# An attention and FFN layer in full f32 by split operands on 8 Trainium2 cores: how two banks are opened, when the key mixes of three blocks and a column copy run, and which transposes come first at the fold

## The chip, the cores and the metric

One Trainium2 chip (trn2), all 8 cores, two dies of four. Each core runs the same program on 2 of the 16 sequences, with no traffic between cores. The metric is the device time of the slowest core in microseconds. The engines of a core are TensorE (PE), VectorE (DVE), ScalarE (ACT), GpSimd (POOL) and SyncE (SP, which issues the DMAs); they run their own instruction lists and meet only at semaphores.

## The reference

Input x has shape (16, 1024, 512), in f32.

```python
qkv = x @ Wqkv.T + bqkv
q, k = rmsnorm(q, gq), rmsnorm(k, gk)          # over the whole width of 512
q, k = apply_rope(q), apply_rope(k)            # 16 heads of 32
qf, kf = relu(q), relu(k)
vk  = einsum('bhlp,bhld->bhpd', [v, 1], kf)    # sums over the sequence
res = einsum('bhpd,bhld->bhlp', vk, qf)
attn = res[..., :-1] / (res[..., -1:] + 1e-6)
y = layernorm(x + rmsnorm(attn @ Wout.T + bout, gout))
y_prev = y shifted by one token (zeros ahead of the first)
yr, yk = mu_r * y + (1 - mu_r) * y_prev, mu_k * y + (1 - mu_k) * y_prev
u = square(relu(yk @ W_k.T))
out = layernorm(y + sigmoid(yr @ W_r.T) * (u @ W_v.T))
```

## The kernel before, in words

A core has 2048 tokens: 16 tiles of 128 (`TILES`), 8 per sequence (`TB`), and for the FFN 8 blocks of two tiles (`BLOCKS`, `BT`). Every large product is made of three passes with operands split into a high and a low half of type f32r: high x high (L396), high x low (L398), low x high (L399). ScalarE writes the high halves by a copy, VectorE (for the receptance mixes GpSimd) the low halves by a subtraction.

The work is laid out by hand in slots, `for s in range(...)`, one list per engine. Slots 0 to 15 make k, q, v of a tile and add its kv product. At slots 9 (`TB + 1`) and 16 the kv sums of a sequence are folded into the output weights: `fold_transposes`, `take_transposes`, `sums_broadcast`, `fold_product` (L472), `fold_high`, `fold_low`. Attention's output runs 9 slots behind (`attn_tile(s)`), its tail (`tail_tile`: o_norm, residual, statistics, y_write) 10, and y's transposition 12 (`Y_LAG`). From slot 16 (`MIX_START`) on the FFN runs, two slots per block b: in the first the key products (`key_product`, L493) and the receptance product of the first tile, in the second the value products (`value_product`). The attention's last tile falls in slot 24, the first of block 4; from slot 25 on `attn_tile(s)` is None, and block 5 begins at slot 26.

The opening: TensorE runs four full-width matmuls on ones (L532), then opens bank psum_k[0] with the key bias, a matmul of one row of `ones` and `bias_row` in plain f32 (`bias_begins`, L388), runs four fillers into psum_t (L538), then k_product(0); behind its first three passes it opens psum_k[1] (`meanwhile`). Its weights come by DMA, and each of the four chunks needs ScalarE's copy (L624) and VectorE's low half (L937).

The y tiles: VectorE transposes a tile in 32 by 32 squares into the one buffer `y_blocks` (`y_transpose`, L1045), SyncE sends it to DRAM by four DMAs (`y_leave`, L309), and `y_return` (L323) brings it back by four per tile into yT, for both tiles of a block. `y_transpose` waits until the four of the tile before have left:

```python
dve.wait_ge(a_yw, t + 1)
need(dve, y_out, 16 * GROUPS * t)
```

The mixes of a block: for each of four chunks of the key (i = 0 to 3) and of the receptance (i = 4 to 7) ScalarE scales y_prev (`before_part`, L753), VectorE adds y times mu (`mixed`, L1065). `mixed_high` (L765, ScalarE) writes two chunks at a time, `mixed_low` the low half: VectorE for the key (L1072), GpSimd for the receptance (L1339). All mixes of block b + 1 belong to the second slot of block b, except that mixed_high(b, 2) and (b, 3) and GpSimd's mixed_low come in the first slot of block b. `before_part(b, 0)` waits for y's return and for `p_c`, the column copy `token_before(b)` (L1317, L1319) by which GpSimd takes the last token of the block before. In the second slot VectorE's list is: o_norm, q_low and q_denominator, h_stats, q_scale, y_transpose, mixed 0 and 1, gated, mixed 2 and 3, mixed_low 0 and 1, mixed 4 to 7, z_stats (without attention, gated comes after mixed_low).

## Time and profile before

| | us |
|---|---|
| three runs | 367.57, 387.05, 386.92 |
| their median | 386.92 |
| the profiled execution | 367.2 |
| span of its slowest core (core 2) | 365.4 |
| spans of its other cores | 362.0 to 364.5 |
| mean granted TensorE clock of its cores | 0.992 to 0.995 |

What lies between the span and the time is 1.8 us of start and end. Times are counted from the first instruction of a core. "Idle before <-releaser", in brackets behind a row, is the time in which that engine had nothing to do just ahead of the row, and the engine and line that ended it. A row that begins with a stretch (A:B) has its length, then the busy us and the instructions of PE, PEld (weight loads), DVE, ACT and POOL, the granted TensorE clock as a share, and DMA share and GB/s. Matmuls are pipelined, so a row's own duration is longer than the distance to the next row.

### The profile page before, as it was taken

To read this page: it belongs to the slowest core of one execution; us is meant where nothing else is said; L and a number is where in the kernel's file an instruction comes from. 1 tells how busy PE (TensorE), PEld (TensorE's weight loads), DVE (VectorE), ACT (ScalarE), POOL (GpSimd) and SP (SyncE) were. 2 spreads that over 40 slices of the span, in tenths; PEclk is the share of its full clock that TensorE was granted. 3 is DMA by queue.
4 is the path that set the end of the run, shared out by engine and by line. 5 is a ranking of instruction groups with operands and counts; after the bars stand their busy time and mean duration, and the time that the engine had idled before them with its cause. 6 is when DMAs were issued, how large, how long until landed. Compare 5 with 4: busy or idle time off the path is not lost.

```text
span 365.4 us, 6449 instructions; the slowest of 8 cores (362.0 to 365.4 us)
## 1 busy us (share of the span) xinstructions
PE 351.1 (96%) x2164; PEld 285.6 (78%) x2164; DVE 269.3 (74%) x454; ACT 226.3 (62%) x461; POOL 189.2 (52%) x293
## 2 busy tenths in 40 slices
PE   8999999999999999999999999999999998979983
PEld 4688787888777888888768897888988877868973
DVE  2357856655689889887799999999999656483744
ACT  4465765557664656655778495776857656456651
POOL 1025554544406676557763468487594845225353
PEclk9999999999999999999999999999999999989999
DMA  6996201011102221136605151433514425141011
GB/s 185 312 293 163 57 30 30 31 29 57 59 1 59 57 60 48 39 80 145 184 1 96 39 114 39 118 88 89 117 49 121 91 69 105 57 78 58 12 57 57
DMA packets 54947, 30.84 MB, mean 84 GB/s; under 512 B 35585, under 2 KB 44417, under 8 KB 54914
## 3 DMA queue, kind: packets, MB, share of 16 engines
q1 hardware_dynamic: 54914, 30.43, 31.4%
q8 instruction: 17, 0.28, 0.3%
q14 instruction: 16, 0.13, 0.1%
HBM read 22.03 MB, written 8.39 MB: 83 GB/s over the span
## 4 chain that ended last, share of the span: by engine, by line
PE 47%; DVE 19%; POOL 10%; issue 10%; ACT 9%; DMA 2%; SPq 1%; ACTq 0%; DVEq 0%; POOLq 0%
DVE area L1065 5%; PE psum_k L396 4%; PE psum_k L398 4%; PE psum_k L399 4%; PE psum_v L396 4%; PE psum_q L396 4%; PE psum_q L398 4%; PE psum_q L399 4%; PE psum_v L398 3%; PE psum_v L399 3%; DVE stats L1033 2%; PE psum_o L396 2%; PE psum_o L399 2%; PE psum_o L398 2%; DMA y_mid<-y_blocks 2%
## 5 line engine op out<-in xcount | busy, mean ns | idle before, releaser
L1241 POOL TENSOR_TENSOR area<-area 128x256 f32<-128x256 f32 x32 | 24.1, 775 | 52.6 <-DVE area L967 52.6
L396 PE MATMUL psum_q<-wa_hi,key_hi 128*128 128x256 f32 x128 | 37.6, 294 | 2.9 <-DVE wa_lo L1072 2.9
L398 PE MATMUL psum_q<-wa_lo,key_hi 128*128 128x256 f32 x128 | 36.9, 288 | 0.0
L396 PE MATMUL psum_v<-wa_hi,area_r 128*128 128x512 f32 (+1 forms) x92 | 36.9, 401 | 0.0
L399 PE MATMUL psum_q<-wa_hi,key_lo 128*128 128x256 f32 x128 | 36.8, 288 | 0.0
L1065 DVE SCALAR_TENSOR_TENSOR area<-area,mu 128x256 f32<-128x256 f32 x64 | 34.1, 588 | 3.1 <-ACT area L753 3.1
L1333 POOL TENSOR_TENSOR area<-area,y 128x512 f32<-128x512 f32 x15 | 22.4, 1491 | 26.1 <-DVE area L1084 26.1
L398 PE MATMUL psum_v<-wa_lo,area_r 128*128 128x512 f32 (+1 forms) x92 | 35.5, 386 | 0.0
L399 PE MATMUL psum_v<-wa_hi,area_r 128*128 128x512 f32 (+1 forms) x92 | 35.4, 385 | 0.0
L765 ACT ACTIVATE wa_hi<-area 128x512 fp32r<-128x512 f32 x32 | 19.6, 625 | 23.7 <-DVE area L1065 23.7
L1241 POOL TENSOR_TENSOR q_ring<-area 128x256 f32<-128x256 f32 x32 | 23.8, 765 | 15.7 <-DVE area L967 15.7
L1298 POOL TENSOR_SCALAR var_eps<-mean_var 128x1 f32<-128x1 f32 x32 | 10.7, 334 | 40.9 <-DVE mean_var L1035 38.3
L1293 POOL TENSOR_TENSOR h_sum<-h_sum,x_res 128x512 f32<-128x512 f32 x16 | 23.8, 1489 | 11.5 <-DVE h_sum L1028 11.5
L1077 DVE TENSOR_TENSOR area_r<-area,area_r 128x512 fp32r<-128x512 f32 x16 | 19.1, 1193 | 13.8 <-ACT area L776 13.7
L753 ACT ACTIVATE area<-area,mu_rest 128x256 f32<-128x256 f32 x56 | 24.5, 497 | 7.1 <-POOL area L1319 4.3
L396 PEld LDWEIGHTS psum_q<-wa_hi,key_hi 128*128 128x128 f32 x128 | 25.2, 197 | 4.3 <-issue 3.3
L946 DVE TENSOR_TENSOR area_r<-area,area_r 128x512 fp32r<-128x512 f32 x16 | 12.2, 762 | 21.0 <-ACT area_r L619 21.0
L396 PE MATMUL psum_k<-wa_hi 128*128 128x512 f32 x64 | 25.2, 393 | 2.5 <-POOL wa_lo L1339 2.5
L396 PE MATMUL psum_o<-fold_hi,qT_hi 128*128 128x512 f32 x64 | 25.9, 405 | 1.1 <-ACT psum_o L636 1.0
L396 PE MATMUL psum_k<-wa_hi,area_r 128*128 128x512 f32 x64 | 26.6, 416 | 0.0
L398 PE MATMUL psum_k<-wa_lo,area_r 128*128 128x512 f32 x64 | 26.2, 409 | 0.0
L399 PE MATMUL psum_k<-wa_hi,area_r 128*128 128x512 f32 x64 | 26.1, 408 | 0.0
(176 smaller groups left out, 1066.2 us busy)
## 6 DMA issues: line engine op xcount, KB each, us to landing
area<-x_T SPq DMA_DIRECT2D x16, 256.0 KB, 2.9
x_res<-x SPq DMA_DIRECT2D x16, 256.0 KB, 2.8
y_mid<-y_blocks SPq DMA_DIRECT2D x64, 64.0 KB
area<-y_mid SPq DMA_DIRECT2D x64, 64.0 KB, 2.8
out<-area SPq DMA_DIRECT2D x15, 256.0 KB, 2.0
y<-w_kqv SPq DMA_DIRECT2D x8, 256.0 KB, 6.9
y<-w_ffn SPq DMA_DIRECT2D x6, 256.0 KB, 8.8
q_ring<-w_kqv SPq DMA_DIRECT2D x4, 256.0 KB, 8.5
```

Source lines behind the costliest of these rows:

```text
L396: nc.tensor.matmul(psum, lhs_hi(c), rhs_hi(c), start=(c == 0 and not onto), stop=False, skip_group_check=onto)
L398: nc.tensor.matmul(psum, lhs_hi(c), rhs_lo(c), start=False, stop=False, skip_group_check=onto)
L399: last = nc.tensor.matmul(psum, lhs_lo(c), rhs_hi(c), start=False, stop=(c == KC - 1), skip_group_check=onto)
L753: nc.scalar.activation((mix_k, mix_r)[i // KC][:, c], yT[:, b % 2, c, 0:BLK], ACT.Copy, scale=mu_rest[:, 1 - i // KC, c:c + 1]).then_inc(a ...
L765: nc.scalar.activation(hi[:, c:c + 2], mix[:, c:c + 2], ACT.Copy).then_inc(a_m, 1)
L946: nc.vector.tensor_tensor(xT_lo[:, s % 2], xT_in[:, s % 2], f32(xT_hi[:, s % 2]), ALU.subtract) \
L1065: nc.vector.scalar_tensor_tensor(out=mix, in0=y_part, scalar=mu[:, 1 - i // KC, c:c + 1], in1=rest, op0=ALU.mult, op1=ALU.add).then_inc(d_ ...
L1077: nc.vector.tensor_tensor(uT_lo[:, 2 * i:2 * i + 2], act_u[:, i], f32(uT_hi[:, 2 * i:2 * i + 2]), ALU.subtract).then_inc(d_ul, 1)
L1241: last = nc.gpsimd.tensor_tensor(parts[0][:, :, side], parts[1][:, :, side], parts[2][:, :, 1 - side], ALU.add)
L1293: nc.gpsimd.tensor_tensor(h_sum[:, n % 2, :], h_sum[:, n % 2, :], x_res[:, n % 2, :], ALU.add) \
L1298: nc.gpsimd.tensor_scalar(var_eps[:, place, n:n + 1], mean_var[:, place, n, 1:2], LN_EPS, None, ALU.add).then_inc(eps_added, 1)
L1333: nc.gpsimd.tensor_tensor(z[:, t % 2, :], z[:, t % 2, :], y[:, t % Y_RING, :], ALU.add).then_inc(p_z, 1)
```

## The change

Four edits. (1) The two banks of the key product are opened by full-width passes: the bias row is split by ScalarE and VectorE into a high and a low half in the first row of two zeroed tiles (in the room of fold_hi and fold_lo), and both are multiplied by a 128-row stationary of ones. Both openings stand ahead of k_product(0), with five fillers before and two behind. (2) `key_mix_ahead(b)` is true for blocks 5, 6 and 7: their before_part and mixed 0 to 3 move into the first slot of the block before, mixed_high 2 and 3 to the end of the second. (3) `token_before(b + 1)` moves from the second slot to the first. (4) At slot 16 the kv transposes come ahead of the query's on TensorE, and their copy ahead of q_high and o_squares on ScalarE. The columns of the diff are moved left by four.

```diff
     bias_row = cut([P, D])[0:1]
+    row_hi, row_lo = fold_hi[:, 0], fold_lo[:, 0]
...
     ones_set, consts_set, t_begun = sem("ones_set"), sem("consts_set"), sem("t_begun")
-    row_in = sem("row_in")
+    row_in, zeros_set, a_row, d_row = (sem(n) for n in ("row_in", "zeros_set", "a_row", "d_row"))
...
         return within(s - ATTN_LAG - 1, TILES)
+    def key_mix_ahead(b):
+        return b < BLOCKS and attn_tile(MIX_START + 2 * b - 1) is None
...
         def bias_begins(psum):
-            nc.tensor.matmul(psum[:, :], ones[0:1, :], bias_row, start=True, stop=False, skip_group_check=True)
-        def product(psum, lhs_hi, lhs_lo, rhs_hi, rhs_lo, ready=None, onto=False, meanwhile=None):
+            for part, row in enumerate((row_hi, row_lo)):
+                nc.tensor.matmul(psum[:, :], ones_r[:, 0:P], row, start=(part == 0), stop=False,
+                                 skip_group_check=True)
+        def product(psum, lhs_hi, lhs_lo, rhs_hi, rhs_lo, ready=None, onto=False):
...
                                         skip_group_check=onto)
-                if meanwhile and c == 0:
-                    meanwhile()
             return last
...
                            lambda c: wa_hi[:, w, c], lambda c: wa_lo[:, w, c],
-                           (lambda c: (d_w[w], c + 1)) if s == 0 else None, onto=True,
-                           meanwhile=(lambda: bias_begins(psum_k[1])) if s == 0 and w == WK else None)
+                           (lambda c: (d_w[w], c + 1)) if s == 0 else None, onto=True)
...
         last.then_inc(t_begun, 1)
-        pe.wait_ge(row_in, 16)
-        bias_begins(psum_k[0])
-        for _ in range(4):
+        for _ in range(5):
+            nc.tensor.matmul(psum_t[:, :], ones_r[:, 0:P], ones_r[:, :], start=True, stop=True)
+        pe.wait_ge(d_row, 1)
+        for psum in psum_k:
+            bias_begins(psum)
+        for _ in range(2):
             nc.tensor.matmul(psum_t[:, :], ones_r[:, 0:P], ones_r[:, :], start=True, stop=True)
...
             if s == MIX_START:
+                fold_transposes(1)
                 q_transposes(n)
-                fold_transposes(1)
                 sums_broadcast(1)
...
         nc.scalar.activation(inv_std[:, 0, 0:1], half[:, 0:1], ACT.Sigmoid)
+        act.wait_ge(zeros_set, 1)
+        act.wait_ge(row_in, 16)
+        nc.scalar.activation(row_hi[0:1], bias_row, ACT.Copy).then_inc(a_row, 1)
         x_high(0)
...
             if s == MIX_START:
+                take_transposes(1)
+                q_high(n)
                 o_squares(m)
-                q_high(n)
-                take_transposes(1)
                 mixed_high(0, 0)
...
                     o_bias(n)
-                mixed_high(b, 2)
-                mixed_high(b, 3)
-                z_write(BT * b - 2)
-                key_act(b, 0)
-                key_act(b, 1)
-                if n is not None:
+                if not key_mix_ahead(b):
+                    mixed_high(b, 2)
+                    mixed_high(b, 3)
+                if n is None:
+                    key_act(b, 0)
+                    z_write(BT * b - 2)
+                    key_act(b, 1)
+                else:
+                    z_write(BT * b - 2)
+                    key_act(b, 0)
+                    key_act(b, 1)
                     o_squares(n)
+                if key_mix_ahead(b + 1):
+                    for i in range(KC):
+                        before_part(b + 1, i)
                 if attn_tile(s + 1) is None:
...
                     q_high(n)
-                if b + 1 < BLOCKS:
+                if b + 1 < BLOCKS and not key_mix_ahead(b + 1):
                     for i in range(KC):
...
                 gate_of(BT * b + 1)
+                if key_mix_ahead(b + 1):
+                    mixed_high(b + 1, 2)
+                    mixed_high(b + 1, 3)
                 if n is not None:
...
+        dve.wait_ge(a_row, 1)
+        nc.vector.tensor_tensor(row_lo[0:1], bias_row, f32(row_hi[0:1]), ALU.subtract).then_inc(d_row, 1)
         x_low(0)
...
                 z_stats(BT * b - 1)
+                if key_mix_ahead(b + 1):
+                    for i in range(KC):
+                        mixed(b + 1, i)
                 if s - Y_LAG < TILES:
...
                     y_transpose(s - Y_LAG)
-                if b + 1 < BLOCKS:
+                if b + 1 < BLOCKS and not key_mix_ahead(b + 1):
                     mixed(b + 1, 0)
...
                     gated(BT * b)
-                if b + 1 < BLOCKS:
+                if b + 1 < BLOCKS and not key_mix_ahead(b + 1):
                     mixed(b + 1, 2)
...
         pool.memset(half[:, 1:2], -0.5)
-        pool.memset(f32(ones_r[:, :]), 1.0)
-        pool.memset(ones[:, :], 1.0).then_inc(ones_set, 1)
+        pool.memset(f32(ones_r[:, :]), 1.0).then_inc(ones_set, 1)
+        pool.memset(f32(row_hi), 0.0)
+        pool.memset(f32(row_lo), 0.0).then_inc(zeros_set, 1)
+        pool.memset(ones[:, :], 1.0)
         pool.memset(v_ext[:, :, :, DH:EW], 1.0)
...
                     residual(m)
+                if b + 1 < BLOCKS:
+                    token_before(b + 1)
                 z_residual(BT * b - 1)
...
                     o_rms(m)
-                if b + 1 < BLOCKS:
-                    token_before(b + 1)
+                if b == 0:
+                    token_before(1)
 ```

## Rows read from the trace of the kernel before

**Rows 1.** Spans and granted clocks of the cores.

```profile
core 2: 365.4 us, clock 0.995
...
core 4: 362.1 us, clock 0.993
```

**Rows 2.** Waits of PE: who, for whom, us in total, times, longest.

```profile
PE psum_q L396 <- DVE wa_lo L1072: 2.9, 4, 1.9
...
PE psum_o L396 <- ACT psum_o L636: 1.0, 1, 1.0
```

**Rows 3.** PE in order of time, core 2, opening: start, us, engine, line, operation.

```profile
8.79 2.07 PE L388 MATMUL psum_k<-area,ones 1*128 1x512 f32 x2
...
15.65 0.63 PE L399 MATMUL psum_k<-wa_hi,area_r 128*128 128x512 f32 x1
16.08 0.63 PE L396 MATMUL psum_k<-wa_hi,area_r 128*128 128x512 f32 x1
...
16.82 0.39 PE L399 MATMUL psum_k<-wa_hi,area_r 128*128 128x512 f32 x1
...
18.43 0.39 PE L396 MATMUL psum_q<-wa_hi,area_r 128*128 128x512 f32 x1
```

**Rows 4.** The same of core 4.

```profile
8.75 1.12 PE L388 MATMUL psum_k<-area,ones 1*128 1x512 f32 x2
...
14.70 0.39 PE L396 MATMUL psum_q<-wa_hi,area_r 128*128 128x512 f32 x1
```

**Rows 5.** The other engines in the opening, in order of time, core 2.

```profile
0.78 0.52 POOL L1343 MEMSET ones_r<- 128x512 f32 x1
...
4.31 0.63 ACT L619 ACTIVATE area_r<-area 128x512 fp32r<-128x512 f32 x1 [2.09 <-DMA area<-x_T]
...
10.10 0.69 DVE L937 TENSOR_TENSOR wa_lo<-y,wa_hi 128x512 fp32r<-128x512 f32 x1 [0.45 <-ACT wa_hi L624]
...
10.71 0.68 DVE L946 TENSOR_TENSOR area_r<-area,area_r 128x512 fp32r<-128x512 f32 x1
```

**Rows 6.** Fold and block 1 in time; last row: busy per engine in a stretch.

```profile
183.65 1.10 PE L472 MATMUL psum_k<-wo,kvT 128*128 128x512 f32 x2 [0.44 <-ACT kvT L725]
...
225.78 0.19 POOL L1319 COPY area<-area 128x4 f32<-128x4 f32 x1
...
226.05 1.71 ACT L753 ACTIVATE area<-area,mu_rest 128x256 f32<-128x256 f32 x4 [2.71 <-POOL area L1319]
...
229.20:252.40 23.20, 23.20 (x129) 20.02 (x130) 22.23 (x39) 16.23 (x33) 16.27 (x24) 1.00 0.37 93
```

**Rows 7.** VectorE in the late blocks, in order of time.

```profile
277.54 1.90 DVE L1065 SCALAR_TENSOR_TENSOR area<-area,mu 128x256 f32<-128x256 f32 x2
...
291.94 0.69 DVE L1045 STREAM_TRANSPOSE y_blocks<-y 128x512 f32<-128x512 f32 x1
...
298.21 0.71 DVE L1045 STREAM_TRANSPOSE y_blocks<-y 128x512 f32<-128x512 f32 x1 [1.46 <-DMA y_mid<-y_blocks]
298.85 1.63 DVE L1065 SCALAR_TENSOR_TENSOR area<-area,mu 128x256 f32<-128x256 f32 x4
...
301.70 0.69 DVE L1072 TENSOR_TENSOR wa_lo<-area,wa_hi 128x512 fp32r<-128x512 f32 x1 [0.62 <-ACT wa_hi L765]
```

**Rows 8.** SyncE's issues, PE, and a stretch with its granted clock, late.

```profile
301.29 5.54 SPq L323 DMA_DIRECT2D area<-y_mid  x8
...
309.14 0.47 PE L396 MATMUL psum_k<-wa_hi 128*128 128x512 f32 x1 [1.39 <-POOL wa_lo L1339]
...
322.14 0.35 PE L396 MATMUL psum_q<-wa_hi,key_hi 128*128 128x256 f32 x1 [1.87 <-DVE wa_lo L1072]
...
330.08 0.47 PE L396 MATMUL psum_k<-wa_hi 128*128 128x512 f32 x1
...
348.05 0.47 PE L396 MATMUL psum_k<-wa_hi 128*128 128x512 f32 x1 [1.07 <-POOL wa_lo L1339]
...
320.00:330.00 10.00, 7.85 (x50) 7.36 (x48) 7.30 (x14) 5.79 (x11) 3.83 (x6) 0.83 0.42 77
```

## The prediction

> **What bounds the kernel now.** I read four views. First the spans of the eight cores: the slowest, core 2, takes 365.4 us and core 4 takes 362.1 [rows 1]. Their programs are the same, so something early or late differs. The table of TensorE's waits is second: its idle time in front of matmuls is short and named. The largest is 2.9 us for VectorE's key low halves (L1072), in four waits, of which one has 1.9 and the other three 1.0 together; 1.0 goes to the output bias (L636) [rows 2]. Third, the order of time in the opening: at the lower of its two levels, 1.2 GHz, a 512-column matmul starts every 0.43 us (15.65 to 16.08), at 2.4 GHz every 0.23 (seven from 16.82 to 18.43). Core 2 goes over only between 16.08 and 16.82 and starts its first query product at 18.43 [rows 3]. Core 4's second opening takes 1.12 us in place of 2.07, so it goes over there, at about 9, and starts that product at 14.70 [rows 4]. That is a difference of 3.73 us, and the spans differ by 3.3: the slow cores are slow because their TensorE ran at 1.2 GHz for longer. The one thing both cores have in that stretch besides full-width matmuls is the two bank openings, 1 by 128 by 512 in plain f32, each two records and some 2.0 us (the one at 8.79 is shown, the first began at 3.50) [rows 3]. Fourth, from 298 us on, I follow the y tiles: VectorE writes y_blocks, four DMAs take it away, and the next transpose waits for them; mixes and their halves follow in the same queue [rows 7, 8].
>
> **The opening.** Removed: two f32 openings at some 2.0 us, 4.0 together. Added: four full-width passes of 0.43 = 1.7 at the low clock, and three more fillers (five ahead and two behind in place of four), 1.3 us at the low clock. By the count of cycles the sum is 4.0 - 1.7 - 1.3 = 1.0 us, and that is not the point. What counts is when the clock rises and when the weights are there.
> New wait: TensorE waits for d_row. GpSimd clears 512 columns in 0.52 us [rows 5] and now does it twice more before zeros_set, so at about 2.3, and consts_set moves from 2.0 to 2.9. ScalarE then copies the row, bounded by its 128 by 512 copy of 0.63, and VectorE subtracts, 0.69 [rows 5]: 2.9 + 0.3 for its first small function + 0.63 + 0.69 = 4.6 us. TensorE has four plus five full-width matmuls from 1.4 on, that is until 5.3, so this wait is covered; without the five fillers it would cost up to 1.5. At the other bound, a row copy that costs less for its one partition in 128, it only comes sooner. Queued behind it on ScalarE is the first x copy, which now begins at 4.31 because of its DMA, with 2.09 idle ahead [rows 5]; the row copy ends at about 3.9 and lies inside that.
> With full-width work from 1.4 us without a break the clock should rise in every core at 5 to 8 us, as core 4 shows that a stretch with little of the narrow opening in it is enough. After that TensorE is ahead of the weights: the fourth low half is done at 10.79 and the second x tile's at 11.39 [rows 5]. So k_product(0) ends near 10.8 + 0.7 = 11.5 and k_product(1), twelve at 0.23, at 14.3. The query product starts at 14.3 in place of 18.43 in core 2 and 14.70 in core 4. Core 2 wins 4.1 and core 4 0.4: both arrive near 361.7, **3.7 us below 365.4**. Bounds: 0 if the clock doesn't rise early, 4.1.
>
> **The fold.** The kv transposes and their copy go ahead of the query ones, which removes the 0.44 us ahead of L472 [rows 6]. The squares of o slip behind two copies by about 1 us, and o_rms, o_norm and VectorE's mixing halves behind them. VectorE hardly idles around here (it is busy 22.2 of 23.2 us in a block [rows 6]) and may pass that on, so I count 0.2 won (bounds 0.5 lost and 0.5 won).
>
> **The column copy.** ScalarE stood 2.71 us ahead of before_part at 226.05, waiting for GpSimd's copy of one column (L1319), queued there behind two chains of small operations; out of it comes the 1.0 us before o_product [rows 2, 6]. One half earlier the copy is there long before. That gives 1.0 to TensorE once. The price: the 0.19 us now stand ahead of z_residual and all that GpSimd does for o_norm of the next half, in three blocks some 0.15 each, 0.45. In a block VectorE is busy 22.2 us and TensorE all of 23.2 [rows 6], and VectorE waits a little for GpSimd's o_rms, so neither can run far ahead of the other: I let nothing of the 1.0 reach the late stage, where VectorE's chain leads; the 0.45 does, less the 0.2 of the fold: **0.25 lost** (bounds 0.45 lost and 1.0 won).
>
> **The three key mixes.** For blocks 5, 6 and 7 four mixes on VectorE and their before_part on ScalarE move from the second slot of the block before to its first. The number of operations is unchanged. Block 5: mixed(5, 0 to 3) now comes after z_stats, at 291.95, and takes 1.6 as at 298.85 [rows 7]; the transpose that began at 291.94 begins at 293.6 and ends at 294.3. Queued behind it are o_norm(15), h_stats(15) and the next transpose. That one can't start until y_blocks is free: before, 292.63 to 298.21, 5.6 us. So it ends at 300.5, 1.6 later than before; only then come mixed_low(5, 0) and (5, 1), ending at 301.1 and 301.8. Before, the second began at 301.70 and ended at 302.4 [rows 7]. TensorE gains about 0.5 there, not the full wait: **the round trip of y_blocks is late next**.
> GpSimd's receptance halves stay behind z(8)'s variance, and that behind the gate product, four more mixes and z_stats on VectorE, all of which follow mixed_low(5, 1) and are 0.6 earlier with it: the wait of 1.39 ahead of 309.14 ends 0.6 earlier [rows 8].
> Block 6: y comes back 1.6 later: its eight issues took 5.54 from 301.29 on [rows 8], a landing takes some 2.8 more (the 5.6 of the round trip less four issues at 0.7), so the last one is in at 309.6 + 1.6 = 311.2. ScalarE does before_part(6) from there, VectorE the mixes to 313.6, the transpose to 314.3, as before; the next ends at 319.9, and now mixed_low(6, 0) ends at 320.5. TensorE starts at 320.6 and runs through; before, it started at 322.14 and stood once more for some 0.3, so about 2.0 are won. Its receptance product follows GpSimd's halves, which are 2.2 earlier with VectorE's part of the block, at 327.9 in place of 330.08 [rows 8]. The stretch at half clock that lay here (mean granted clock 0.83 in ten us, after idle of 1.87 [rows 8]) was hidden by that very wait.
> Block 7: the mixes are ready by 334, TensorE is late next, and the wait of 1.07 ahead of 348.05 goes too [rows 8]. From 327.9 on: 5.5 + 5.5 + 5.8 = 16.8 of matmuls to 344.7, against 348.05: **3.4 won**. Bounds: 0.5 (block 5 alone) and 7: the waits of 0.7, 1.39, 2.1 and 1.07, and 1.7 of the low clock.
>
> A moved mix takes 0.4 us beside a quiet GpSimd, but two took 1.90 beside its 512-column add [rows 7]. In the new place of block 5 GpSimd has only one-column operations, so I use 0.4. The Trainium skill, "SBUF — State Buffer", section "Who interferes with whom", says that a VectorE instruction with two SBUF inputs and a GpSimd one that reads SBUF exclude each other for the whole instruction. By that rule the four mixes could each stand behind an operation of some 0.5 and the late gain would be up to 2 us smaller, as the whole chain shifts. The trace agrees beside the large add (1.90 for two) and not beside the small operations (1.63 for four).
>
> **The sum.** 365.4 - 3.7 - 3.4 + 0.25 = 358.6 of span. The profiled execution took 367.2 in all, 1.8 more than its span: **360.4 us**. The profiled execution is one like the lowest of the runs shown, 367.57; their median, 386.92, lies 5% above both, and the forecast is for an execution like the profiled one.
>
> **Rivals.**
> 1. Only the opening pays: 367.2 - 3.7 = 363.5 us. The round trip of y_blocks eats the late gain: the transposes of tiles 12 to 15 come in pairs, each 5 to 5.6 us apart, and every us by which the first is later is passed on. For it: the transpose at 298.21 ends a wait of 1.46 for the DMA [rows 7]. Against: in block 6 the first transpose has 1.6 of slack. Chance 0.16.
> 2. The clock falls once in the open. The waits that stay are 1.1 to 1.5 us; the clock was down in the ten us that hold the wait of 1.87, which bounds it from above [rows 8]. If it falls behind the wait ahead of the receptance product of block 6, or in the opening, where TensorE would stand 1.3 to 1.8 for weights, 1.7 us are lost: 362.1. Chance 0.17.
> 3. The openings aren't what holds the clock down: no gain at the start, 367.2 - 3.1 = 364.1. Against: cores 2 and 4 run the same instructions and differ in when the clock rose [rows 3, 4]. Chance 0.08.
> 4. All late waits go, 7 us, and the 1.0 of the output bias arrives: 367.2 - 3.7 - 7 - 1 = 355.5. Against: mixed_low stands behind the transpose in VectorE's queue. Chance 0.05.
> 5. Slower: ScalarE now waits for y's return in the first half, in order ahead of z_write, the gate and the next high halves. If the returning DMAs land 5.2 us later than worked out above, before_part(6) and again before_part(7) come 5.2 later: key(6) 3 us later than before, key(7) 6, less 3.7 of the opening: 369.5. It decides from 1.8 us of delay per return on for the late gain, and from some 4.5 for the whole. Against: the transfers of that stage have landed within the 5.6 us round trip. Chance 0.04.
>
> **How the numbers follow.** The forecast has the remaining 0.50, its own spread 358.9 to 361.8 (fold and copy +-0.5, mixes 0.4 to 0.5 each, round trip 4.9 to 5.6). Range: 358.2 to 364.2, which takes in cases 1 to 3 and leaves out 4 and 5. About 2% is what a measurement of this kernel can tell from no change; 2% below 367.2 is 359.9. Faster by more: case 4 and the lower two fifths of the forecast, 0.25. Slower by more: case 5, 0.04. Within: 0.71.
>
> **What would show it.** Opening: 0.23 us spacing by 8 us in every core, first query product at 14.0 to 14.6 and equal within 0.5 over the cores, and spans equal within 1 us. Fold: no idle ahead of L472. Copy: no wait of before_part for L1319 and no 1.0 for L636. Late: the wait for y_blocks ahead of the transpose still there, in front of mixed_low; TensorE idle ahead of the keys of blocks 5 and 6 near 1 us each, before the receptance of block 7 none. Wrong it would be if the clock fell in the opening, or if y_t(12) slipped by more than 2.5 us.

## The result, and the profile after

The time fell from 367.57 us to 364.0: two executions of the changed kernel gave 364.01 and 364.08, two of the kernel before 367.57 and 367.98, in the same session. The ratio is 0.990 (95% interval 0.986 to 0.994). The medians of all four executions each, 373.84 and 377.45, mix in executions in which one die was disturbed at a lower clock, so only the undisturbed ones are compared, here and in all that follows. The forecast was 360.4 with a range of 358.2 to 364.2. So some 3.5 us came, where 6.8 were forecast, and the measurement sits at the range's upper end.

The first view is that of the spans of the cores after:

```profile
core 0: 358.8 us, clock 0.997
core 1: 362.2 us, clock 0.997
core 2: 360.1 us, clock 0.996
core 3: 360.7 us, clock 0.999
core 4: 359.1 us, clock 0.997
core 5: 361.7 us, clock 0.999
core 6: 361.6 us, clock 0.999
core 7: 361.0 us, clock 0.997
```

Cores 0 and 4 are where the forecast put the slowest one (358.6); six others are up to 3.4 us longer with the same program and the same clock. In [rows 1] the cores differed as well, but there by the opening. So the opening is the next view, TensorE in order of time in core 2 (start, us, engine, line, operation), against [rows 3]:

```profile
5.36 0.46 PE L395 MATMUL psum_k<-fold_hi,ones_r 128*128 128x512 f32 x1
5.66 0.39 PE L395 MATMUL psum_k<-fold_lo,ones_r 128*128 128x512 f32 x1
...
8.85 0.49 PE L404 MATMUL psum_k<-wa_hi,area_r 128*128 128x512 f32 x1 [1.17 <-DVE wa_lo L958]
9.18 0.39 PE L406 MATMUL psum_k<-wa_lo,area_r 128*128 128x512 f32 x1
...
14.13 0.39 PE L404 MATMUL psum_q<-wa_hi,area_r 128*128 128x512 f32 x1
```

Matmuls stand 0.23 us apart from the second opening pass on; TensorE now waits for weights (1.17), and the first query product starts at 14.13 in place of 18.43. Over the eight cores it starts at 13.65 to 14.44. The opening is no longer what separates the cores.

I subtract it: **the body** of a core is its span less the start of its first query product. Before, it was 346.6 to 347.5 in all eight cores (core 2: 365.4 - 18.43 = 347.0). After, it is 344.9 in cores 0 and 4 (358.8 - 13.93; 359.1 - 14.23), 346.0 in core 2, and 347.0 to 347.9 in the other five. Those five have gained nothing behind the opening.

What stands in the body shows in the table of TensorE's waits of core 1 (who, for whom, us in total, times, longest), against [rows 2]:

```profile
PE psum_q L404 <- DVE wa_lo L1093: 6.1, 5, 2.1
PE psum_k L404 <- POOL wa_lo L1365: 2.4, 2, 1.2
...
PE psum_kv L404 <- DVE wa_lo L963: 0.4, 1, 0.4
```

The 1.0 for the output bias is gone and so is the 0.44 ahead of the folded product; the wait for VectorE's key low halves is 6.1, where it was 2.9 in core 2 [rows 2] and 2.7 in core 1. In order of time, core 1:

```profile
230.96 0.36 PE L404 MATMUL psum_q<-wa_hi,key_hi 128*128 128x256 f32 x1 [0.85 <-DVE wa_lo L1093]
...
255.10 0.36 PE L404 MATMUL psum_q<-wa_hi,key_hi 128*128 128x256 f32 x1 [0.90 <-DVE wa_lo L1093]
...
279.11 0.35 PE L404 MATMUL psum_q<-wa_hi,key_hi 128*128 128x256 f32 x1 [0.76 <-DVE wa_lo L1093]
...
300.20 0.36 PE L404 MATMUL psum_q<-wa_hi,key_hi 128*128 128x256 f32 x1 [1.46 <-DVE wa_lo L1093]
...
307.39 0.47 PE L404 MATMUL psum_k<-wa_hi 128*128 128x512 f32 x1 [1.21 <-POOL wa_lo L1365]
...
320.96 0.36 PE L404 MATMUL psum_q<-wa_hi,key_hi 128*128 128x256 f32 x1 [2.14 <-DVE wa_lo L1093]
...
328.16 0.47 PE L404 MATMUL psum_k<-wa_hi 128*128 128x512 f32 x1 [1.22 <-POOL wa_lo L1365]
```

The first three, ahead of the keys of blocks 2, 3 and 4, are new. Cores 0 and 4 have none of them, core 2 has the last only. What VectorE did before them is the decisive view: GpSimd and VectorE in the second slot of block 1, first core 0, then core 1.

```profile
221.57 1.84 POOL L1319 TENSOR_TENSOR h_sum<-h_sum,x_res 128x512 f32<-128x512 f32 x1
221.58 0.68 DVE L1018 SCALAR_TENSOR_TENSOR q_prod<-q_ring,k_sum 128x512 f32<-128x512 f32 x1
222.30 0.69 DVE L1022 TENSOR_REDUCE den<-q_prod 128x16 f32<-128x512 f32 x1
```

```profile
221.97 1.29 POOL L1319 TENSOR_TENSOR h_sum<-h_sum,x_res 128x512 f32<-128x512 f32 x1
221.99 1.83 DVE L1018 SCALAR_TENSOR_TENSOR q_prod<-q_ring,k_sum 128x512 f32<-128x512 f32 x1
223.85 0.69 DVE L1022 TENSOR_REDUCE den<-q_prod 128x16 f32<-128x512 f32 x1
```

The residual of GpSimd and the denominator product of VectorE, which read two SBUF tiles each, begin 0.01 to 0.02 us apart. ("Held" is a reading of the durations: an instruction that takes 0.68 us elsewhere takes 1.83 here.) In core 0 VectorE passes (0.68) and GpSimd is held (1.84); in core 1 GpSimd passes (1.29) and VectorE is held (1.83): 1.15 us, in each of three blocks. The same place before, in core 1:

```profile
224.91 0.19 POOL L1319 COPY area<-area 128x4 f32<-128x4 f32 x1
224.95 0.70 DVE L997 SCALAR_TENSOR_TENSOR q_prod<-q_ring,k_sum 128x512 f32<-128x512 f32 x1
225.06 1.74 POOL L1293 TENSOR_TENSOR h_sum<-h_sum,x_res 128x512 f32<-128x512 f32 x1
```

The column copy stood there. With its 0.19 us ahead, GpSimd begins 0.11 to 0.13 us later than VectorE in blocks 1 and 2 of all eight cores. In block 3, where a shorter MEMSET of 0.11 us (L1317) stands in the copy's place, the margin is only some 0.03, again in all cores:

```profile
271.21 0.11 POOL L1317 MEMSET area<- 128x4 f32 x1
271.25 0.68 DVE L997 SCALAR_TENSOR_TENSOR q_prod<-q_ring,k_sum 128x512 f32<-128x512 f32 x1
271.28 1.80 POOL L1293 TENSOR_TENSOR h_sum<-h_sum,x_res 128x512 f32<-128x512 f32 x1
```

VectorE passed in every core and block. After the change GpSimd's record begins 0.00 to 0.02 earlier than VectorE's, whoever passes. Moving the copy out turned a decided order into a tie.

### The profile page after: what moved, and what is told of

Its sections match the earlier page's. It is cut to its first block, busy times and chain, and to the rows that moved or that the text cites. A ratio compares the mean times of both kernels' runs of the same rounds, so it can differ in the third digit from the quotient of the medians.

```text
span 362.2 us, 6460 instructions; the slowest of 8 cores (358.8 to 362.2 us)
## 1 busy us (share of the span) xinstructions
PE 344.6 (95%) x2167; PEld 282.2 (78%) x2167; DVE 272.4 (75%) x455; ACT 226.3 (62%) x462; POOL 191.7 (53%) x295
## 4 chain that ended last, share of the span: by engine, by line
PE 50%; DVE 20%; POOL 10%; issue 8%; ACT 6%; DMA 4%; SPq 1%; DVEq 0%; POOLq 0%; ACTq 0%
DVE area L1086 6%; PE psum_k L404 5%; PE psum_k L406 5%; PE psum_k L407 5%; PE psum_q L404 4%; PE psum_q L407 4%; PE psum_q L406 4%; PE psum_v L404 4%; PE psum_v L406 4%; PE psum_v L407 4%; POOL wa_lo L1365 3%; DVE q_prod L1018 2%; PE psum_o L404 2%; DMA y_mid<-y_blocks 2%; PE psum_o L407 2%
## 5 line engine op out<-in xcount | busy, mean ns | idle before, releaser
L404 PE MATMUL psum_q<-wa_hi,key_hi 128*128 128x256 f32 x128 | 36.7, 287 | 6.1 <-DVE wa_lo L1093 6.1
L404 PE MATMUL psum_v<-wa_hi,area_r 128*128 128x512 f32 (+1 forms) x92 | 36.9, 401 | 0.0
L406 PE MATMUL psum_q<-wa_lo,key_hi 128*128 128x256 f32 x128 | 36.2, 283 | 0.0
L406 PE MATMUL psum_v<-wa_lo,area_r 128*128 128x512 f32 (+1 forms) x92 | 35.5, 386 | 0.0
L1086 DVE SCALAR_TENSOR_TENSOR area<-area,mu 128x256 f32<-128x256 f32 x64 | 34.0, 586 | 0.0
L1359 POOL TENSOR_TENSOR area<-area,y 128x512 f32<-128x512 f32 x15 | 20.9, 1396 | 23.1 <-DVE area L1105 23.1
L404 PEld LDWEIGHTS psum_q<-wa_hi,key_hi 128*128 128x128 f32 x128 | 24.5, 191 | 7.6 <-issue 7.5
L1319 POOL TENSOR_TENSOR h_sum<-h_sum,x_res 128x512 f32<-128x512 f32 x16 | 22.4, 1403 | 10.7 <-DVE h_sum L1049 10.7
L1098 DVE TENSOR_TENSOR area_r<-area,area_r 128x512 fp32r<-128x512 f32 x16 | 18.8, 1176 | 11.9 <-ACT area L783 11.9
L404 PE MATMUL psum_k<-wa_hi 128*128 128x512 f32 x64 | 25.3, 396 | 2.4 <-POOL wa_lo L1365 2.4
L404 PE MATMUL psum_k<-wa_hi,area_r 128*128 128x512 f32 x64 | 25.4, 398 | 1.1 <-DVE wa_lo L958 1.1
L404 PE MATMUL psum_o<-fold_hi,qT_hi 128*128 128x512 f32 x64 | 25.8, 403 | 0.2
L404 PE MATMUL psum_q<-wa_hi,area_r 128*128 128x512 f32 x64 | 25.4, 398 | 0.0
L406 PE MATMUL psum_o<-fold_lo,qT_hi 128*128 128x512 f32 x64 | 25.0, 390 | 0.0
L406 PE MATMUL psum_k<-wa_lo,wa_hi 128*128 128x512 f32 x64 | 25.0, 390 | 0.0
```

The source lines that it names most:

```text
L404: nc.tensor.matmul(psum, lhs_hi(c), rhs_hi(c), start=(c == 0 and not onto), stop=False, skip_group_check=onto)
L406: nc.tensor.matmul(psum, lhs_hi(c), rhs_lo(c), start=False, stop=False, skip_group_check=onto)
L1086: nc.vector.scalar_tensor_tensor(out=mix, in0=y_part, scalar=mu[:, 1 - i // KC, c:c + 1], in1=rest, op0=ALU.mult, op1=ALU.add).then_inc(d_ ...
L1098: nc.vector.tensor_tensor(uT_lo[:, 2 * i:2 * i + 2], act_u[:, i], f32(uT_hi[:, 2 * i:2 * i + 2]), ALU.subtract).then_inc(d_ul, 1)
L1319: nc.gpsimd.tensor_tensor(h_sum[:, n % 2, :], h_sum[:, n % 2, :], x_res[:, n % 2, :], ALU.add) \
L1359: nc.gpsimd.tensor_tensor(z[:, t % 2, :], z[:, t % 2, :], y[:, t % Y_RING, :], ALU.add).then_inc(p_z, 1)
```

## The experiments

**The rival theories.** Theory A: the tie. Theory B: the work that was moved holds the keys back in itself. The first four kernels tell them apart and price the opening.

The spacer puts a GpSimd operation of the copy's size where the copy was, and nothing else:

```diff
                     if b == 0:
                         token_before(1)
+                    elif b + 1 < BLOCKS:
+                        nc.gpsimd.tensor_copy(spare[:, :], half[:, 0:1].to_broadcast([P, 4]))
                     if m is not None:
                         residual(m)
```

> The changed kernel, with one small GpSimd copy (128 x 4 elements) where the column copy stood in the second slots, so that GpSimd's residual starts a little after VectorE's query product (the denominator product, q_prod). Theory A, a race of two engines: in the changed kernel the two are released within about 0.02 us of each other, and whichever is first makes the other slow (q_prod 0.68 or 1.83 us in blocks 1 to 3). Then here q_prod takes 0.68 to 0.70 in all cores and blocks, the waits of TensorE ahead of the key products of blocks 2 to 4 (0.85, 0.90, 0.76 in core 1) are gone, the spans of all eight cores are 358.8 to 359.5 us as those of cores 0 and 4 are now, and the time is 360.7 to 361.3 us. Theory B, the late work that was moved (the key mixes, or the early column copy's 0.65 us) is what holds the key products back: the waits stay in the same six cores and the time stays at 363.5 to 364.3.

Measured 361.84 us, ratio 0.9855 (0.9839 to 0.9871), spans 357.8 to 360.1. Core 2, same place:

```profile
222.37 0.19 POOL L1433 COPY spare<-half 128x4 f32<-128x4 f32 x1
222.40 0.70 DVE L1019 SCALAR_TENSOR_TENSOR q_prod<-q_ring,k_sum 128x512 f32<-128x512 f32 x1
222.52 1.73 POOL L1320 TENSOR_TENSOR h_sum<-h_sum,x_res 128x512 f32<-128x512 f32 x1
```

The product takes 0.68 to 0.70 in all cores and blocks, and 2.2 us come back by an added instruction; bodies are 344.2 to 345.6. Theory A holds, though the time is 0.5 above its expected range. The slowest core is 0.6 above the expected 359.5: some cores keep 0.3 to 0.4 ahead of two key products, to which the last experiments return.

The converse makes VectorE late:

```diff
                         q_low(n)
+                        if b > 0:
+                            nc.vector.tensor_copy(spare[:, :], half[:, 0:1].to_broadcast([P, 4]))
                         if n + 1 < TILES:
                             q_denominator(n + 1)
```

> The changed kernel, with one small VectorE operation (128 x 4 elements) ahead of q_prod in the second slots of blocks 1 and later, so that GpSimd's residual is always first. Theory A (the race): q_prod takes 1.8 us in blocks 1 to 3 in all eight cores, also in cores 0 and 4, where it took 0.68; their spans rise from 358.8 and 359.1 to 361 or more, and the slowest core is at 362 to 362.7, a time of 364 to 364.6. Theory B (the moved work): cores 0 and 4 stay without waits and at 359 to 359.5, since an operation of some 0.1 us per block costs 0.1 to 0.3 in all.

Measured 364.46 us (0.9909 to 0.9942), spans 361.2 to 363.1. Bodies are 347.4 to 348.0 in all eight, where cores 0 and 4 had 344.9. How it happened I had wrong: in core 2 the product itself stays short.

```profile
222.03 1.28 POOL L1322 TENSOR_TENSOR h_sum<-h_sum,x_res 128x512 f32<-128x512 f32 x1
222.04 1.30 DVE L1237 COPY spare<-half 128x4 f32<-128x4 f32 x1
223.25 0.68 DVE L1019 SCALAR_TENSOR_TENSOR q_prod<-q_ring,k_sum 128x512 f32<-128x512 f32 x1
```

The copy of four elements is held instead, until the residual is done, and everything behind it in the queue. In two places (core 4 at 221.73, core 6 at 245.87) the product was the one held, 1.79. All eight cores now lose three times, and all are as long as the losers of the changed kernel: theory B falls. In cores 0, 2 and 5 the clock also fell behind the wait ahead of the key of block 6 (granted 0.66 to 0.81 from 320 to 325 us).

The copy back at its place, for the blocks that don't need it early:

```diff
-                    if b + 1 < BLOCKS:
+                    if key_mix_ahead(b + 1):
                         token_before(b + 1)
                     z_residual(BT * b - 1)
...
-                    if b == 0:
-                        token_before(1)
+                    if b + 1 < BLOCKS and not key_mix_ahead(b + 1):
+                        token_before(b + 1)
```

> The changed kernel with the column copy back at its old place in the second half for blocks 1 to 4, and early only for the blocks whose key mixes come a slot ahead. Theory A: the copy again stands ahead of the residual, q_prod takes 0.7 in all cores and blocks, the one wait for the output accumulator (1.0 us before) comes back, and the slowest span is 359.0 to 360.0, a time of 361 to 362. Theory B: nothing but the 1.0 us wait changes, and the time is 364 to 365.

Measured 361.48 us, ratio 0.9848 (0.9832 to 0.9865), spans 358.6 to 359.6, bodies 344.4 to 344.9. The product takes 0.68 to 0.71 in all cores and blocks and the wait ahead of the output product is back (0.57 to 0.97 us), as theory A had it. Without its third edit the change gives 5.9 us (367.4 to 361.48) in place of 3.5.

The third edit alone on the kernel before:

```diff
                     if m is not None:
                         residual(m)
+                    if b + 1 < BLOCKS:
+                        token_before(b + 1)
                     z_residual(BT * b - 1)
...
-                    if b + 1 < BLOCKS:
-                        token_before(b + 1)
+                    if b == 0:
+                        token_before(1)
```

> The kernel before with the early column copy alone. If the copy had nothing but its own price, the wait of 1.0 for the output bias goes and the time is 366 to 367.5. By the theory of the tie (residual and q_prod released within 0.02 us of each other once the copy no longer stands between) q_prod takes 1.83 in place of 0.7 in blocks 1 to 3 in some cores, TensorE gets new waits ahead of the key products of blocks 2 to 4 there, and a slow core that loses is 1.5 to 3 us longer: a time of 368 to 370.5.

Measured 370.52 us against 367.21, ratio 1.0091 (1.0078 to 1.0104): slower. Six cores lose the tie three times, core 6 once, core 0 never. Bodies: core 0 has 347.6 (before 347.4), core 6 348.5, the six others 350.0 to 350.6. One loss costs about 1 us of span, three cost 3, and the end is set by whoever loses most. A part of the 3.3 in time is the draw of the opening: cores 1 and 4, the longest, start their first query product at 18.53 and 18.57, as late as core 2 did before.

**The opening alone,** on the kernel before:

```diff
-                nc.tensor.matmul(psum[:, :], ones[0:1, :], bias_row, start=True, stop=False, skip_group_check=True)
+                for part, row in enumerate((row_hi, row_lo)):
+                    nc.tensor.matmul(psum[:, :], ones_r[:, 0:P], row, start=(part == 0), stop=False,
+                                     skip_group_check=True)
```

(and the rest of the first edit with it).

> The kernel before with the full-width openings alone (the bias split into two parts, the passes of TensorE reordered); mixes, column copy and fold as before. If the opening is worth what the first query product says (slowest core from 18.43 to 14.4), the slowest span falls from 365.4 to 361.3 to 362.0 and the time to 363 to 364. If the clock's late rise was made good elsewhere in the slow cores, the time stays over 365.5. The late stage should then show its idle stretches and its fallen clock as before (0.66 to 0.89 around 320 us).

Measured 363.69 us against 367.4, a gain of 3.7, ratio 0.9906 (0.989 to 0.9921); spans 360.9 to 362.1, first query products at 13.86 to 14.79, bodies 346.7 to 347.4 as before. The late clock fell in three cores only (granted 0.73 to 0.75 from 320 to 325), and their bodies, 347.1 to 347.4, are no longer than those of the others. The term of 3.7 was met, and it is the whole of what the changed kernel's slowest core won.

Two more take the version with the copy back and change the opening passes. First one row in place of 128, count and length kept:

```diff
-                    nc.tensor.matmul(psum[:, :], ones_r[:, 0:P], row, start=(part == 0), stop=False,
+                    nc.tensor.matmul(psum[:, :], ones_r[0:1, 0:P], row[0:1], start=(part == 0), stop=False,
```

> The version with the column copy back (361.48 us), in which the four opening passes take one row of the ones and one row of the bias parts (1 by 128 by 512) in place of all 128. Count and length of the passes stay. Theory N, narrow work is what keeps TensorE at its lower level: matmuls then still start every 0.43 us after the openings in some cores, where they now start every 0.23 us from 5.2 to 7.4 on; the change of distance comes 2 us or more later, and the first query product of the slowest core starts at 15 to 18 in place of 14.4, a time of 362 to 365. Theory L, only the length of the plain f32 openings (4.0 us in place of 1.7) or their place in the order counted: the distance changes at 5 to 8 us in all cores, and the time stays at 361.2 to 362.0.

Measured 362.68 us (361.54 to 363.74; ratio 0.9851 to 0.9898) against 361.48. Cores 0 and 2 start the query product at 16.34 and 16.22; matmuls stand 0.43 us apart there until 13.2. The other six start at 13.95 to 15.21. The two intervals overlap (that of the version with the copy back is 0.9832 to 0.9865), so it is the trace that decides here. Then plain f32 over one row, at the new place:

```diff
-                for part, row in enumerate((row_hi, row_lo)):
-                    nc.tensor.matmul(psum[:, :], ones_r[:, 0:P], row, start=(part == 0), stop=False,
-                                     skip_group_check=True)
+                nc.tensor.matmul(psum[:, :], ones[0:1, :], bias_row, start=True, stop=False, skip_group_check=True)
```

> The version with the column copy back (361.48 us), with the two openings in plain f32 over one row again (1 by 128 by 512, some 2.0 us each), but at their new place: both behind five full-width fillers, two fillers behind them. By theory N the clock rises late, as before the change (between 9 and 17 us, differing by core), the first query products spread over 14.7 to 18.4 and the time is 363 to 365.5. By a rival, that only the place counted (no opening between the fillers and the first product's start at 3.5 us, none in the middle of the first product), the clock rises at 5 to 8 us and the time stays at 361.2 to 362.2.

Measured 363.51 us (ratio 0.9885 to 0.9915): 2.0 above the full-width passes. Five cores start at 17.24 to 17.63, three at 14.91 to 15.07. So the place in the order isn't it. A part of the 2.0 is the length of the openings themselves, up to 3.78 us in place of 1.7. Core 1 shows more, TensorE in order of time:

```profile
5.31 1.98 PE L394 MATMUL psum_k<-area,ones 1*128 1x512 f32 x4
...
7.79 0.39 PE L402 MATMUL psum_k<-wa_hi,area_r 128*128 128x512 f32 x1
8.02 0.40 PE L404 MATMUL psum_k<-wa_lo,area_r 128*128 128x512 f32 x1
...
9.56 0.63 PE L405 MATMUL psum_k<-wa_hi,area_r 128*128 128x512 f32 x1
9.99 0.63 PE L402 MATMUL psum_k<-wa_hi,area_r 128*128 128x512 f32 x1
```

There the clock had risen ahead of the openings: all four records take 1.98 us (core 0: 3.78) and the matmuls behind stand 0.23 apart. Then it falls back to 1.2 GHz, 0.43 apart and granted 0.50 from 9.2 to 11.6 us, among full-width matmuls without a gap. I counted in every kernel the last place where two distances in a row were 0.42 to 0.43. With full-width passes (ten kernels, 80 cores) it is never later than 7.1 us; with one-row passes (four kernels, 32 cores) it is later than 8 us in 29 and later than 10 us in 23, up to 16.9. Which cores are the late ones differs from run to run. Why one row does it is not shown.

**The moved mixes and the fold.** The fold in its old order, the rest as in the version with the copy back:

```diff
-                    fold_transposes(1)
                     q_transposes(n)
+                    fold_transposes(1)
...
-                    take_transposes(1)
-                    q_high(n)
                     o_squares(m)
+                    q_high(n)
+                    take_transposes(1)
```

> The version with the column copy back (361.48 us) with the fold in its old order too, that is the kernel before with the full-width openings and the moved mixes alone. Against the openings alone (363.69) it gives the price of the moved mixes, forecast at 3.4; measured so far with the fold is 2.2. If the fold is worth the 0.2 forecast, the time is 361.5 to 361.9; if the new wait of 0.40 at the end of the fold eats its 0.44, it is 361.3 to 361.6.

Measured 361.15 us (ratio 0.9824 to 0.9863), so no worth of the fold can be seen: 361.48 with and 361.15 without, ratios whose intervals overlap, mean bodies 344.6 and 344.5. The mixes are worth 363.69 - 361.15 = 2.5 us, where 3.4 were forecast. The two versions ran in different sessions; by their ratios it is 2.3, by their mean bodies (347.2 and 344.5) 2.7.

What holds the late stage shows on VectorE in the version with the copy back, core 0:

```profile
288.78 1.64 DVE L1086 SCALAR_TENSOR_TENSOR area<-area,mu 128x256 f32<-128x256 f32 x4
290.33 0.71 DVE L1066 STREAM_TRANSPOSE y_blocks<-y 128x512 f32<-128x512 f32 x1
...
296.63 0.71 DVE L1066 STREAM_TRANSPOSE y_blocks<-y 128x512 f32<-128x512 f32 x1 [2.28 <-DMA y_mid<-y_blocks]
297.27 1.25 DVE L1093 TENSOR_TENSOR wa_lo<-area,wa_hi 128x512 fp32r<-128x512 f32 x2
```

The low halves for which TensorE stands are ready to be made (ScalarE finished the high halves at 294.0 and 295.3), but they are queued behind a transposition that waits for its buffer; and that buffer was taken 1.6 us late, because the four moved mixes stand ahead of the first transposition. Two reorderings follow. First the low halves ahead of the second transposition:

```diff
+                    if key_mix_ahead(b + 1):
+                        mixed_low(b + 1, 0)
+                        mixed_low(b + 1, 1)
                     if s - Y_LAG < TILES:
                         y_transpose(s - Y_LAG)
...
-                    if b + 1 < BLOCKS:
+                    if b + 1 < BLOCKS and not key_mix_ahead(b + 1):
                         mixed_low(b + 1, 0)
                         mixed_low(b + 1, 1)
```

> The version with the column copy back (361.48 us), in which VectorE takes the key's two low halves of blocks 5, 6 and 7 ahead of the second transposition (which waits 2.28 us for the DMA that empties its buffer), not behind it. If that wait is what the key products of blocks 5 and 6 still stand for (0.55 and 1.62 in core 0), they start some 0.5 and 1.6 us earlier, and the slowest span falls by 1.0 to 2.1 to 357.5 to 358.6: a time of 359.4 to 360.5. Rival: the low halves wait for ScalarE's high halves just as long, or the receptance products take over the wait (1.21 each now): a time of 360.9 to 361.6.

Measured 360.19 us, ratio 0.9807 (0.9792 to 0.9822). Both waits ahead of keys 5 and 6 are gone; the receptance products keep 0.90 and 1.77 (core 0), the rival's point. In cores 3 and 4 the clock fell behind the second of these waits (2.01 and 2.17 there; granted 0.77 and 0.70 from 325 to 330), and these are the longest, 358.4 and 358.5 against 356.2 to 357.3. In cores 2, 5 and 6 it stayed at 1.00 behind still longer ones (2.30, 2.43 and 2.33). Then also:

```diff
+                    if s - Y_LAG < TILES:
+                        y_transpose(s - Y_LAG)
                     if key_mix_ahead(b + 1):
                         for i in range(KC):
                             mixed(b + 1, i)
-                    if s - Y_LAG < TILES:
-                        y_transpose(s - Y_LAG)
```

> The same with the first transposition also ahead of the four moved mixes in the first slots, so that the round trip of its buffer starts 1.6 us earlier. Expected 359.0 to 360.2: up to 0.5 below the version with the low halves first alone, if y's return then lets the mixes of the next block start earlier; nothing more than that version if the mixes, now behind the transposition, only come 0.7 later.

Measured **356.27 us**, ratio 0.9699 (0.9685 to 0.9714), spans 352.7 to 354.3. I had expected 0.5 of this step and 3.9 came. Core 0:

```profile
288.25 0.70 DVE L1066 STREAM_TRANSPOSE y_blocks<-y 128x512 f32<-128x512 f32 x1
288.87 1.64 DVE L1086 SCALAR_TENSOR_TENSOR area<-area,mu 128x256 f32<-128x256 f32 x4
...
293.40 1.41 DVE L1093 TENSOR_TENSOR wa_lo<-area,wa_hi 128x512 fp32r<-128x512 f32 x2
294.72 0.70 DVE L1066 STREAM_TRANSPOSE y_blocks<-y 128x512 f32<-128x512 f32 x1
295.35 0.65 DVE L1105 TENSOR_TENSOR area<-psum_kv,area 128x512 f32<-128x512 f32 x1
```

The second transposition waits no longer, and the gate product and the four receptance mixes behind it come 1.25 earlier than with the low halves alone (295.93 against 297.18), in block 6 already 2.7 (313.42 against 316.13). TensorE has no late wait over 0.3 left, and the clock stays at 1.00 in all cores from 290 to 345 us. Bodies fall from 341.6 to 343.9 to 338.9 to 339.4. I had looked at y's return and not at the receptance mixes behind the transposition.

With TensorE leading to the end, the early copy was tried again on this version, with the spacer:

> The version with both reorderings of VectorE (356.27 us), with the column copy early again and the small GpSimd copy in its old place. With the late waits gone, TensorE leads to the end, so that the 1.0 us ahead of the output product should now reach the end: 355.2 to 355.8. If the early copy has a price of its own that TensorE now feels, or the late stage takes the gain back, 356.0 to 357.0.

Measured 357.01 us, ratio 0.973 (0.9712 to 0.9747): 0.7 above, and bodies 1.5 above (340.4 to 341.0). VectorE and TensorE in core 3:

```profile
225.93 0.71 DVE L1067 STREAM_TRANSPOSE y_blocks<-y 128x512 f32<-128x512 f32 x1 [0.40 <-DMA y_mid<-y_blocks]
...
230.59 0.35 PE L405 MATMUL psum_q<-wa_hi,key_hi 128*128 128x256 f32 x1 [0.54 <-DVE wa_lo L1094]
```

The 1.0 us of TensorE does come in block 1 and is handed back: VectorE reaches the transposition before its buffer is free (0.40, 0.45 and 0.36 in three blocks), and beside the early copy, itself 0.65 us long, a low half of VectorE takes 1.11 in place of 0.97, so that VectorE's first slot is 0.15 longer. TensorE's new waits ahead of three keys, 0.54, 0.58 and 0.34, sum to 1.5. So with the tie resolved the early copy still costs: 0.4 us (spacer against copy back), here 0.7 of time. Both pairs of intervals touch, but the mean bodies say the same: 345.0 against 344.6, and 340.7 against 339.1.

Last, the best version with the fold in its old order:

> The version with both reorderings of VectorE (356.27 us), with the fold in its old order. Without the fold's reordering the version before it measured 361.15 against 361.48 with it. If the reordering of the fold costs (its new wait of 0.40 takes back the 0.44, and the squares of o come later), this is 355.8 to 356.1; if it was worth the 0.2 forecast and the 0.3 seen was the chip, 356.3 to 356.6.

Measured **355.70 us**, ratio 0.9688 (0.9671 to 0.9705), against 0.9699 (0.9685 to 0.9714) with it. The intervals overlap and the mean bodies are 339.2 with the old order and 339.1 with the new: no difference can be seen here either. Both versions beat both kernels; this one is 11 us below the kernel before and 8 below the changed one.

## Why the prediction was wrong, step by step

- **The opening: right in mechanism and size.** 3.7 forecast, 3.7 measured alone; matmuls 0.23 apart by 7.6 us in every core. The first query product came at 13.65 to 14.44, somewhat earlier than the 14.0 to 14.6 forecast and 0.8 apart over the cores, not within 0.5. The first idle time for weights is 1.17 in core 2, where the prediction had 1.3 to 1.8.
- **The column copy: the step that failed.** It was costed where it arrived (0.45) and where it waited (1.0), and not where it left. "0.25 lost" left out that its 0.19 us kept two engines apart that can't run together. The measured price is 2.5 us of time (364.0 against 361.48; 1.9 by the ratios of the two sessions, 3.0 by the slowest bodies), 3.3 alone on the kernel before. The prediction had the rule in hand for the moved mixes: the Trainium skill, "SBUF — State Buffer", section "Who interferes with whom", has it that a VectorE instruction with two SBUF inputs and a GpSimd one that reads SBUF exclude each other and that issue order decides who blocks. By that rule the trace's 0.68 and 1.84 in one core and 1.83 and 1.29 in another are the two outcomes of one tie, and the trace agrees. It wasn't asked of the slot that the copy left. With the tie resolved the edit costs 0.4 to 0.7 of time, so a loss of 0.25 to 0.45 was sound as far as it went. That nothing of the 1.0 reaches the late stage was right too: in core 0 the wait ahead of the key of block 5 is 1.66 after the change and 0.55 with the copy back.
- **The moved mixes: right mechanism, size off.** 2.5 measured for 3.4. The error is in block 6: the working let the mixes begin when y was back (312.0). In the version with the copy back, core 0, they began at 309.48, which on the scale of before (18.43 - 14.98 = 3.45 later) is 312.9, with no wait ahead: they stood behind VectorE's key low half and statistics. That is 0.9 late, and the transposition and the key after it with them: on the same scale the key of block 6 starts at 318.30 + 3.45 = 321.75, where 320.6 was forecast. The receptance waits came much as the working has them: 1.21 in block 5 (from 1.39), 1.21 in block 6, where its times leave some 1.3 (the key's matmuls take 6.0 from 320.6 on, and 327.9 was forecast), none in block 7. Two sums of the working are slightly off, 4.6 for 4.5 ahead of d_row and 2.0 for 1.8 won at the key of block 6; neither is a term of the forecast. The moved mixes did not stand beside GpSimd work (1.64 for four), and that the round trip of y_blocks is late next was right: reordering VectorE's queue around it gave 5.2 us.
- **The clock: rival 2 didn't occur in the profiled execution.** The granted clock is 1.00 from 290 to 345 us in all eight cores, with waits up to 2.14, where it was 0.83 in core 2 [rows 8]. It was near: in five experiments it fell in 15 cores between 290 and 345 us, most often behind a wait of 1.87 to 2.17 us in block 6, but in two cores of the copy-alone kernel also behind one of 1.36 and 1.45, with 0.28 more right behind, in block 5.
- **The fold: nothing for the 0.2 forecast.** The 0.44 ahead of the folded product is gone, and 0.41 stand at 194.71 (core 1) ahead of the next kv product, for VectorE's low half. A stall moved, not removed.
- **The sum.** 358.6 of span was met by the cores that won the tie (358.8, 359.1), partly by luck: a mix term too large by 0.9 and an opening start somewhat earlier cancel. The forecast time was 3.6 too low. Of that the copy is 2.5 - 0.45 = 2.1, the mixes 0.9 and the fold 0.2; the rest is no more than the sessions differ. "Spans equal within 1 us" was the sign that I had asked for, and it is what the profile after refutes at first sight: 3.4.
- **The rivals.** Rivals 1 and 3 name times near the measured one (363.5 and 364.1), but not for what happened. The moved mixes paid 2.5, against rival 1, and the opening 3.7, against rival 3; what took the gain back was the tie, which no rival names.

Which core wins the tie, and why, is open. Starts 0.01 apart went to VectorE in core 0 and 0.02 apart to GpSimd in core 1, at the limit of what the rows resolve. It is not fixed by the core: in the second execution of the changed kernel (364.08) cores 0 and 4 took 360.2 and 362.3.

## What to carry to other kernels

When an instruction is moved away, look at what it kept apart where it was, above all on GpSimd beside VectorE: an order that holds by 0.03 to 0.13 us is part of the design, and a small spacer (0.19 us here) may be worth ten times its length. If equal programs end at different times on the cores, subtract a common early mark and compare the durations of the same operation across cores before believing any average. And in a queue, what others wait for goes ahead of what waits itself: two reorderings of a few lines gave 5.2 us, more than all four edits together had given.

## What the runs showed of the hardware

- Two engines whose instructions begin 0.00 to 0.02 us apart go either way, and the loser stands for most of the other's instruction: 0.68 becomes 1.83 on VectorE beside 1.29, 1.29 becomes 1.84 on GpSimd beside 0.68. A margin of 0.02 to 0.04 for VectorE was enough in every core (block 3 of the kernel before).
- A small instruction is held as well: a copy of 128 by 4 took 1.30 us beside a 1.28 us residual, and 0.16 where it passed. The Trainium skill, "SBUF — State Buffer", section "Who interferes with whom", has it that a VectorE copy can contend with GpSimd when its operands meet certain conditions; the trace agrees that it can.
- Behind one-row matmuls the clock rose late or fell back, with TensorE busy throughout, in cores that change from run to run (29 of 32 later than 8 us and 23 later than 10, 0 of 80 with full-width passes).
- Before the clock has first risen the granted clock's column reads 1.00 even while matmuls stand 0.43 us apart (core 2 before, 11 to 16 us); there the distance is what can be trusted. Where it fell after a rise, the two agree (0.50 and 0.43 apart in core 1 above).
- The length of a late wait alone doesn't decide: 2.43 left the clock at 1.00 in one core, 2.01 brought it down in another core of the same kernel, and 1.36 with 0.28 more right behind did in another kernel.
